# Dense graph attention: the exponents stand in PSUM, TensorE adds the row of shifts, and the keys become the weights

**Profile.** The page is one execution under the profiler, slowest core; times in us unless marked ns, Lnnn a source line. Parts: engine busy times, 40 slices in busy tenths (PEclk is TensorE's granted clock), DMA queues, the critical chain, the costliest instruction groups (busy, mean ns, idle before and its releaser), DMA issues. The chain is left out here.

```text
span 2572.7 us, 43123 instructions
## 1 busy us (share of the span) xinstructions
PE 1945.1 (76%) x12703; PEld 1530.0 (59%) x12710; DVE 1569.1 (61%) x3947; ACT 430.8 (17%) x839; POOL 1430.2 (56%) x1330
## 2 busy tenths in 40 slices
PE   6554599967776668777777777777777776899998
PEld 3242477646776558666556666666556665556665
DVE  8878477458888798568545864486439653212222
ACT  0220132144443600010001000100010001212221
POOL 3777677636665767647773777377736773000000
PEclk8555799975555789888877887789778977899999
DMA  3000000210000112212121221211224221000000
GB/s 117 1 1 2 12 10 10 110 37 1 0 1 14 41 47 53 49 43 53 53 52 38 53 53 53 39 52 53 54 38 149 53 54 25 8 0 0 0 0 10
DMA packets 56397, 92.59 MB, mean 36 GB/s; under 512 B 25917, under 2 KB 40361, under 8 KB 55498
## 3 DMA queue, kind: packets, MB, share of 16 engines
q0 software_dynamic: 40768, 63.28, 10.7%
q1 hardware_dynamic: 15498, 27.55, 3.0%
HBM read 75.38 MB, written 15.29 MB: 35 GB/s over the span
## 5 line engine op out<-in xcount | busy, mean ns | idle before, releaser
L1571 POOL DMA_INDIRECT arena<-node_rows,idx x894 | 853.5, 955 | 413.9 <-issue 200.2
L1419 PE MATMUL ps<-arena,scratch 128*128 128x145 f32 x3720 | 663.0, 333 | 185.5 <-issue 83.4
L1419 PEld LDWEIGHTS ps<-arena,scratch 128*128 128x128 f32 x3720 | 569.3, 216 | 280.7 <-issue 275.6
L1523 DVE TENSOR_SCALAR scratch<-lane,rec,logits 128x128 f32<-128x128 f32 x1860 | 525.0, 361 | 275.3 <-PE ps L1419 270.3
L1954 PE MATMUL ps<-arena,h_sb 128*128 128x512 f32 (+1 forms) x720 | 256.5, 514 | 0.0
L689 POOL DMA_INDIRECT sorted_edges<-rec,idx x177 | 191.0, 1079 | 80.6 <-issue 52.4
L503 POOL DMA_INDIRECT paired_edges<-attr_part,idx x167 | 175.7, 1052 | 87.5 <-issue 50.3
L1954 PEld LDWEIGHTS ps<-arena,h_sb 128*128 128x128 f32 x720 | 136.3, 191 | 115.4 <-issue 115.2
L1376 PE MATMUL ps<-scratch,arena 128*128 128x80 bf16 x2880 | 155.5, 213 | 47.2 <-DVE scratch L1460 28.1
L1376 PEld LDWEIGHTS ps<-scratch,arena 128*128 x2880 | 139.5, 105 | 62.9 <-issue 56.8
L2040 DVE TENSOR_TENSOR arena<-ps,arena 128x512 f32<-128x512 f32 (+1 forms) x36 | 21.3, 592 | 227.7 <-PE ps L1954 227.7
(11 more groups left out here) (390 smaller groups left out, 2678.7 us busy)
## 6 DMA issues: line engine op xcount, KB each, us to landing
arena<-node_rows,idx POOLq DMA_INDIRECT x930
edge_counts<-arena SPq DMA_DIRECT2D x1, 6400.0 KB, 20.2
arena<-edge_counts SPq DMA_DIRECT2D x1, 6400.0 KB, 19.7
sorted_edges<-rec,idx POOLq DMA_INDIRECT x177
paired_edges<-attr_part,idx POOLq DMA_INDIRECT x167
node_rows<-h_sb SPq DMA_DIRECT2D x12, 192.0 KB, 2.0
sorted_edges<-rec SPq DMA_DIRECT2D x1, 2112.0 KB, 11.0
rec<-sorted_edges SPq DMA_DIRECT2D x1, 2112.0 KB, 8.0
```

The costliest lines, as they stand in the source:

```text
L1419: mm = pe.matmul(g.ps[:, bass.ds(at + hd * g.HEAD, STEP)], hot[:, c % HOTS, hd, :], ring[:, c % SLOTS, :], start=False, stop=True, skip_gr ...
L1523: last = dve.tensor_scalar(hot[:, k, hd, :], g.lane[:], g.rec[:, ch, R_DLO:R_DLO + 1], lg[:, ch, hd:hd + 1], ALU.is_equal, ALU.mult)
L1571: pool.indirect_dma_start(ring[:, ch % SLOTS, 0:D], None, g.table, bass.IndirectOffsetOnAxis(ap=g.idx[:, 0, ch:ch + 1], axis=0)).then_inc( ...
```

**Old kernel.**

| what | us |
|---|---|
| median of 3 runs | 2584.08 |
| lowest and highest | 2575.61, 2584.10 |
| the profiled execution's time | 2574.53 |
| its span | 2572.7 |
| PE busy | 1945.1 (76%) |
| VectorE (DVE) busy | 1569.1 (61%) |
| GpSimd (POOL) busy | 1430.2 (56%) |
| ScalarE (ACT) busy | 430.8 (17%) |

**Task.**

```python
h = jnp.maximum(_layernorm(x, axis=-1), 0.0)
# features = h: (1250, 128); H = 4 heads of f_out = 32
self_idx = jnp.arange(n); src = concat([edge_src, self_idx]); dst = concat([edge_dst, self_idx])
key = (features @ W_w + W_b).reshape(n, h, f_out)
s_dst = jnp.einsum('nhf,hf->nh', key, a_dst)
s_src = jnp.einsum('nhf,hf->nh', key, a_src)
e = leaky_relu(s_dst[dst] + s_src[src] + a_b, negative_slope=0.2)
m = segment_max(e, dst, num_segments=n)
e_exp = jnp.exp(e - m[dst])
denom = segment_sum(e_exp, dst, num_segments=n)
alpha = e_exp / denom[dst]
out = segment_sum(alpha[:, :, None] * key[src], dst, num_segments=n)
x = x + out.reshape(n, h * f_out)
```

**Patch.** The six unit buffers and the GpSimd addition go. ScalarE writes the relu of a unit into three banks of PSUM; two such places (`exponent`) alternate. TensorE adds the row of shifts there: the shifts of a head are split into three bfloat16 parts, turned and spread once a head, and three bfloat16 matmuls over 30 partitions with weights of ones accumulate onto what ScalarE wrote. ScalarE takes the exponential in place in PSUM, and VectorE reads it from there and writes the weights to one of four buffers in SBUF. For the sums the 33 key columns are now TensorE's weights and the 1280 columns of the unit move past them, in three matmuls in place of ten; the sums of a head come out turned, are copied by ScalarE at the head's end, and are turned back by 40 transposes after the last unit. The destination scores of each head are now made as a row by a matmul (eight such rows in place of four, at the start), and the two sets of rows that TensorE and ScalarE made for each head go. Units go in pairs, and VectorE searches 3, 3, 2, 2 and 0 tiles after the five pairs of a head.

```diff
-    BUFS, AHEAD = 6, 2
+    BUFS = 4
...
+    PAIRS = H * T // 2
+    OWN_PAIRS = T // 2
+    LARGEST = (3, 3, 2, 2)
...
     line = flat[:, 0:H * NP].rearrange("p (h n) -> p h n", h=H)
-    second = flat[:, H * NP:(H + 2) * NP].rearrange("p (k n) -> p k n", k=2)
+    own_row = flat[:, H * NP:2 * H * NP].rearrange("p (h n) -> p h n", h=H)
...
     lot = Lot(g.scratch[:].bitcast(BF16))
-    ring = [lot.take([P, NP]), lot.take([P, NP])] + [flat[:, (H + 2 + k) * NP:(H + 3 + k) * NP] for k in range(2)] + [spare[:, 0:NP], g.hT[:]]
+    ring = [lot.take([P, NP]), lot.take([P, NP]), spare[:, 0:NP], g.hT[:]]
     assert len(ring) == BUFS
...
+    thirds = lot.take([P, 3 * T], BF16)
+    spread = [lot.take([P, T, P], BF16), spare[:, NP:NP + NP // 2].bitcast(BF16).rearrange("p (t e) -> p t e", t=T)]
...
+    K0, K1 = HALF, HALF + 3 * T
+    assert K1 <= P
...
-    def units():
-        return [(h, s) for h in range(H) for s in range(T)]
+    def exponent(u):
+        at = u % 2 * 1536
+        return g.ps[:, at:at + NP]
+
+    SUMS = ((bank[6], 0, 0, 512), (bank[6], HALF, 512, 1024), (bank[7], 0, 1024, NP))
+    rest_rows = bank[7][K0:K1, 256:256 + P // 2].bitcast(BF16)
+
+    def unit(u):
+        return divmod(u, T)
+
+    LINES = ((0, 0), (1, 0), (0, 1), (0, 2), (0, 3), (1, 1), (1, 2), (1, 3))
...
-        def node_line(h):
-            if h:
-                pe.wait_ge(q["line_copied"], 3 * h)
+        def node_line(k):
+            kind, h = LINES[k]
+            col = D + h if kind else D + H + h
             for n, (p, e) in enumerate(halves(g)):
-                pe.matmul(bank[4 + n][:, 0:e - p], g.w1x[:, D + H + h:D + H + h + 1].broadcast_to([P, P]), g.hT[:, p:e],
+                if k:
+                    pe.wait_ge(q["line_copied"], 3 * k - 3 + n + 1)
+                pe.matmul(bank[4 + n][:, 0:e - p], g.w1x[:, col:col + 1].broadcast_to([P, P]), g.hT[:, p:e],
...
-        for h in range(1, H):
-            node_line(h)
+        for k in range(1, len(LINES)):
+            node_line(k)
+
+        def turn_rest(h):
+            pe.wait_ge(q["split"], h + 1)
+            pe.transpose(rest_rows, thirds, g.identb[:]).then_inc(q["rest_turned"], 1)
+
+        def add_rest(u):
+            h, s = unit(u)
+            if s == 0:
+                pe.wait_ge(q["rest_spread"], h + 1)
+            pe.wait_ge(q["above"], u + 1)
+            moved = spread[h % 2].rearrange("p t e -> p (t e)")
+            for n, (p, e) in enumerate(halves(g)):
+                mm = pe.matmul(exponent(u)[:, p:e], g.ones16[K0:K1, 0:P], moved[K0:K1, p:e], start=False, stop=True, skip_group_check=True)
+            mm.then_inc(q["added"], 1)
+
+        def sum_keys(u, n):
+            h, s = unit(u)
+            if n == 0:
+                pe.wait_ge(q["weights"], u + 1)
+            if s == 0 and h:
+                pe.wait_ge(q["sums_copied"], 3 * (h - 1) + n + 1)
+            into, row, p, e = SUMS[n]
+            mm = pe.matmul(into[row:row + FX, 0:e - p], keys[:, s, h, :], ring[u % BUFS][:, p:e], start=s == 0, stop=s == T - 1,
+                           skip_group_check=True)
+            if n == 2:
+                mm.then_inc(q["used"], 1)
+
+        pe.wait_ge(q["line_copied"], 3 * len(LINES))
         pe.wait_ge(q["keys_copied"], 3)
-        for b in range(4):
-            pe.matmul(bank[b], g.zerob[:, 0:P], g.zerob[:], start=True, stop=True, skip_group_check=True)
-
...
-        def rows(h, k):
-            pe.wait_ge(q["shifts"], h + 1)
-            if h or k:
-                pe.wait_ge(q["rows_copied"], 6 * h + 3 * k)
-            else:
-                pe.wait_ge(q["line_copied"], 3 * H)
-            col = (own, rest)[k]
-            for n, (p, e) in enumerate(halves(g)):
-                for t in range(p // P, e // P):
-                    mm = pe.matmul(bank[4 + n][:, t * P - p:t * P - p + P], col[:, h, t:t + 1].broadcast_to([P, P]), g.ident[:],
-                                   start=True, stop=True)
-                mm.then_inc(q["rows"], 1)
-        rows(0, 0)
-        rows(0, 1)
-        for u, (h, s) in enumerate(units()):
-            pe.wait_ge(q["weights"], u + 1)
+        for b in range(6):
+            mm = pe.matmul(bank[b], g.zerob[:, 0:P], g.zerob[:], start=True, stop=True, skip_group_check=True)
+        mm.then_inc(q["cleared"], 1)
+        turn_rest(0)
+        add_rest(0)
+        add_rest(1)
+        for k in range(PAIRS + 1):
+            h, own_pair = divmod(k, OWN_PAIRS)
+            if own_pair == OWN_PAIRS - 1 and h < H - 1:
+                turn_rest(h + 1)
+            if k:
+                for n in range(3):
+                    sum_keys(2 * k - 2, n)
+                sum_keys(2 * k - 1, 0)
+            if k < PAIRS - 1:
+                add_rest(2 * k + 2)
+            if k:
+                sum_keys(2 * k - 1, 1)
+            if k < PAIRS - 1:
+                add_rest(2 * k + 3)
+            if k:
+                sum_keys(2 * k - 1, 2)
+        for h in range(H):
+            pe.wait_ge(q["sums_copied"], 3 * (h + 1))
             for t in range(T):
-                mm = pe.matmul(place(t, h), ring[u % BUFS][:, t * P:(t + 1) * P], keys[:, s, h, :], start=False, stop=True,
-                               skip_group_check=True)
-            mm.then_inc(q["used"], 1)
-            if h < H - 1 and s in (T // 2 - 1, T // 2):
-                rows(h + 1, 0 if s < T // 2 else 1)
+                tr = pe.transpose(place(t, h), line[0:FX, h, t * P:(t + 1) * P], g.ident[0:FX, 0:FX])
+        tr.then_inc(q["sums_turned"], 1)
 
     @block.scalar
     def _(act):
-        for h in range(H):
+        for k, (kind, h) in enumerate(LINES):
+            row = (own_row if kind else line)[:, h]
+            if k == 1:
+                act.wait_ge(q["own_bias"], 1)
+            bias = own_bias[:, h:h + 1] if kind else g.bias1[:, D + H + h:D + H + h + 1]
             for n, (p, e) in enumerate(halves(g)):
-                act.wait_ge(q["lines"], 3 * h + n + 1)
-                act.activation(line[:, h, p:e], bank[4 + n][:, 0:e - p], ACT.Identity,
-                               bias=g.bias1[:, D + H + h:D + H + h + 1]).then_inc(q["line_copied"], 1)
-
-        def rows(h, k):
-            row = second[:, h % 2] if k else line[:, h]
-            if k and h >= 2:
-                act.wait_ge(q["shifted"], T * (h - 1))
-            for n, (p, e) in enumerate(halves(g)):
-                act.wait_ge(q["rows"], 6 * h + 3 * k + n + 1)
-                act.copy(row[:, p:e], bank[4 + n][:, 0:e - p]).then_inc(q["rows_copied"], 1)
+                act.wait_ge(q["lines"], 3 * k + n + 1)
+                act.activation(row[:, p:e], bank[4 + n][:, 0:e - p], ACT.Identity, bias=bias).then_inc(q["line_copied"], 1)
+
         def above(u):
-            h, s = units()[u]
-            if s == 0:
-                act.wait_ge(q["rows_copied"], 6 * (h + 1))
-            if u >= BUFS:
-                act.wait_ge(q["used"], u - BUFS + 1)
-            act.activation(ring[u % BUFS], line[:, h], ACT.Relu, scale=0.8, bias=parts[:, 0, s, h:h + 1]).then_inc(q["above"], 1)
-
-        rows(0, 0)
-        rows(0, 1)
-        for u in range(AHEAD):
-            above(u)
-        for u, (h, s) in enumerate(units()):
-            act.wait_ge(q["shifted"], u + 1)
-            act.activation(ring[u % BUFS], ring[u % BUFS], ACT.Exp, bias=parts[:, 1, s, h:h + 1]).then_inc(q["exps"], 1)
-            if h < H - 1 and s in (T // 2 + 1, T // 2 + 2):
-                rows(h + 1, s - T // 2 - 1)
-            if u + AHEAD < H * T:
-                above(u + AHEAD)
-
-    @block.gpsimd
-    def _(pool):
-        for u, (h, s) in enumerate(units()):
-            pool.wait_ge(q["above"], u + 1)
-            if s == 0:
-                pool.wait_ge(q["rows_copied"], 6 * (h + 1))
-            pool.tensor_tensor(ring[u % BUFS], ring[u % BUFS], second[:, h % 2], ALU.add).then_inc(q["shifted"], 1)
+            h, s = unit(u)
+            if u >= 2:
+                act.wait_ge(q["weights"], u - 1)
+            act.activation(exponent(u), own_row[:, h], ACT.Relu, scale=0.8, bias=parts[:, 0, s, h:h + 1]).then_inc(q["above"], 1)
+
+        def raised(u):
+            h, s = unit(u)
+            act.wait_ge(q["added"], u + 1)
+            act.activation(exponent(u), exponent(u), ACT.Exp, bias=parts[:, 1, s, h:h + 1]).then_inc(q["exps"], 1)
+
+        def keep_sums(h):
+            act.wait_ge(q["used"], T * (h + 1))
+            for into, row, p, e in SUMS:
+                act.copy(line[0:FX, h, p:e], into[row:row + FX, 0:e - p]).then_inc(q["sums_copied"], 1)
+
+        act.wait_ge(q["cleared"], 1)
+        above(0)
+        above(1)
+        for k in range(PAIRS):
+            raised(2 * k)
+            raised(2 * k + 1)
+            if k % OWN_PAIRS == 1 and k > OWN_PAIRS:
+                keep_sums(k // OWN_PAIRS - 1)
+            if k < PAIRS - 1:
+                above(2 * k + 2)
+                above(2 * k + 3)
+        keep_sums(H - 1)
 
...
```

(67 more changed lines are left out.)

**Outcome.** Change in run time: -3.8%.

The kernel after takes 2480.95 us (median of 4 runs, 2478.11 to 2485.17), the kernel before 2579.85 us in the same comparison: a ratio of 0.9616, 95% interval 0.9592 to 0.964. That is 98.9 us less; the forecast was 2513 us with 2485 as its lower end. The gain stands almost wholly in the changed stage. From the first search to the first instruction that reads the finished sums, the stage took 807.47 - 546.8 = 260.7 us before and 710.88 - 547.7 = 163.2 us after, 97.5 us less.

What follows compares the result with a forecast made beforehand. The prediction took VectorE and GpSimd, slowing each other, to bound the stage: 145 + 10 + 11 - 6 = 160 us against 234, a gain of about 74, cut to 70. It predicted 2513 us, range 2485 to 2545.

Steps and rivals of the forecast that it cites:

- its short durations: In the stage, without GpSimd: VectorE's weighting at 1.48 us instead of 3.54 in the median, its search at 1.49 us.
- all of it lies on the path: The stage's whole gain, about 74 us, shortens the program, since the next stage waits for the stage's sums.
- the price of a pair of units: In the stage, two units processed together take 6 to 8 us; 20 pairs take 120 to 160, likely 145.
- waiting at the three changes of head: Between the stage's heads, waiting adds about 10 us in all to the time of the 20 pairs.
- the forecast's own prices: Per pair: VectorE 7.5 or 6.0 us with searches, 3.0 us without; ScalarE 5.4; TensorE 4 to 7.4.
- ScalarE's four passes: For each pair of units, ScalarE makes four passes of about 1.36 us, 5.4 us a pair.
- The addition of the shifts on TensorE: In each unit, adding the shifts on TensorE was estimated to cost 0.5 to 1.0 us.
- The end: At the stage's end, three copies and 40 transposes add an estimated 11 us.
- The start: At the stage's start, doing without two sets of rows saves about 6 us.
- the sum had 160: The new stage's time: 145 + 10 + 11 - 6 = 160 us against 234, a gain of about 74.
- unseen waits: For waits not foreseen, a little was taken off the program's gain: 70 us instead of about 74.
- The forecast's way to a slower kernel: Clock low and a pair's steps in turn: about 12 us a pair, stage 255, program about 2605; slower had chance 0.03.

**Why the forecast had the right direction and was too small.**

The main cause of the 98.9 us is that two limits which stood close behind each other went at once: VectorE and GpSimd holding each other up, and TensorE's many short products. With GpSimd's addition left out alone the kernel gained 59.7 us (2521.17 us), and TensorE was then busy for 39.85 of 40 us. With the products turned alone it gained 11.6 us (2569.24 us), and VectorE was still busy for 39.14 of 40 us. With both it gained 82.4 us (2494.36 us), more than the 71.3 us of the two summed. The new kernel's stage is another 13.6 us shorter than with these two parts and nothing else of the change, and 8.6 us of that lie at the start, where TensorE and ScalarE no longer make and copy two sets of rows before the first weighting (VectorE's product of a unit's exponentials with the counts). Read from the stage itself, the 97.5 us by which it became shorter are 8.8 us from the first search to the first weighting (30.9 to 22.1), 85.1 us from there to the end of the last weighting (221.0 to 135.9) and 3.7 us at the end (8.9 to 5.2).

These are the windows of the new kernel's four heads, from each head's first weighting to the next's, the last one to the end of the last weighting (length; busy time of TensorE, its weight loads, VectorE, ScalarE and GpSimd; granted clock). Only the first three have searches for the next head's largest scores on VectorE:

```profile
569.76:604.85 35.09, 26.03 (x74) 6.28 (x74) 31.75 (x41) 25.82 (x20) 0.00 (x0) 0.79 0.00 1
604.85:641.38 36.53, 30.18 (x95) 7.75 (x94) 31.84 (x40) 27.10 (x23) 0.00 (x0) 0.88 0.00 0
641.38:676.69 35.31, 27.26 (x90) 6.97 (x88) 31.84 (x41) 27.22 (x23) 0.00 (x0) 0.93 0.00 1
676.69:705.68 28.99, 26.89 (x93) 7.44 (x93) 14.66 (x10) 23.13 (x20) 0.00 (x0) 0.91 0.00 0
```

- That VectorE would fall to its short durations without GpSimd was right. Weighting and search take 1.48 and 1.49 us; before, they took up to 4.17 and 4.19 us beside an addition. With a GpSimd addition put back beside each unit of the new kernel, the searches that met an addition rose to 3.9 to 4.1 us, and the program took 2532.82 us. The Trainium skill, in "SBUF — State Buffer", section "Who interferes with whom", says that a VectorE instruction with two SBUF inputs contends with a GpSimd instruction that reads SBUF, and one with at most one SBUF input, outside its two-port performance modes, does not. This case agrees: the weighting, which now reads one operand from PSUM, stayed at 1.48 us beside the same additions.
- That all of it lies on the path was right: the stage became 97.5 us shorter and the program 98.9 us.
- The step that failed is the price of a pair of units, "likely 145" us for 20 pairs "plus about 10 for waiting at the three changes of head". From first to last weighting the stage took 135.9 us, those changes included. VectorE's waits for exponentials at the three changes come to 9.3 us (2.14 and 1.35, 2.14, 2.14 and 1.51), about the 10 set down; so the 20 pairs took some 127 us, 18 less than the 145. By the forecast's own prices VectorE and ScalarE alone come to 3 x 30 + 27 = 117 us. What stood on top, 28 us, it did not itemise; its reasons were TensorE at the low clock of the old stage, up to 7.4 us a pair, and waits for the two places in PSUM. In the three heads with searches VectorE was the limit, not TensorE: it was busy for 31.8 us of the 35.1, 36.5 and 35.3 us that they took, against 30 us in the forecast's own prices. TensorE was busy for 26.0 to 30.2 us of them, at a granted clock of 0.79 in the first and 0.88 and 0.93 in the next two. The last head took 29.0 us, with 14.7 us of work for VectorE: its last pairs came 5.5 us apart, about ScalarE's four passes (5.4 us in the forecast), its first two took 8.3 and 6.8 us.
- The addition of the shifts on TensorE was priced at 0.5 to 1.0 us a unit, from no row. A unit's three matmuls took 0.71 us where the clock was high and 1.24 us where it was low. TensorE was not the limit of the searching heads, so this changed little.
- The end was mis-sized too: it was given "an estimated 11 us" for three copies and 40 transposes, while from the last weighting to the first read of the sums it took 5.2 us, the 40 transposes 2.67 us of it. The old kernel had 8.9 us there, the products of its last two units, so the end became shorter.
- The start was about right: a saving of about 6 us was set down. The forecast counted the stage from the old kernel's first GpSimd addition, at 573.3 us; with the 0.9 us taken off by which the searches began later, the new kernel's first weighting comes 4.4 us before that point. The three terms together, 4.4 us off the start, 135.9 and 5.2, give 137 us where the sum had 160; this is the 23 us that the forecast lacked. The few microseconds that it took off for unseen waits went the wrong way as well.
- The forecast's way to a slower kernel, a pair's steps in turn at the low clock in about 12 us, did not come about: by the rows above a pair took some 6.4 us, with the engines' work on it overlapped.

The forecast saw TensorE nearly full in the old kernel's last head, but not that with VectorE's work shortened it would be the limit throughout, had its products stayed as they were. With the old products put into the new kernel, it took 2566.72 us: TensorE was busy for 38.8 to 40 of 40 us at a granted clock of 0.50. A unit's products are then 20 records of 33 columns, each behind a load of 128 x 128 weights, 4.46 us in all at that clock. Turned, they are six records of up to 512 columns, 2.77 us at the low clock and 1.48 at the high. In the last head of the old kernel these 4.46 us a unit stood beside additions of 4.14 us, a distance of a third of a microsecond.

One thing is open. In the few places where the clock was high the old products took 2.3 to 2.5 us a unit, and the shifts take 0.71 us there; two such units, about 6.4 us, would fit into the 7 us of a pair. How much of the turned products' worth is less work, and how much is that TensorE was granted a higher clock with them, no run separates. An estimate from the rows at the low clock alone: the old products with the shifts need 2 x (4.46 + 1.24) = 11.4 us a pair, the turned ones 2 x (2.77 + 1.24) = 8.0, so at that clock the turned products would still have been above the 7 us of a pair.

**What to carry to other kernels.**

Where two engines are each nearly full in a stage, taking work from one shows only the distance to the other (59.7 and 11.6 us alone here, 82.4 us together); price the second limit from its own rows at the clock of that stretch before adding up a gain. In this stage a GpSimd operation on SBUF was paid for by VectorE's operations with two SBUF operands beside it (3.9 to 4.1 us in place of 1.49), so such a cost is to be looked for there; the operation with one operand in PSUM stayed at 1.48 us. In a product with few columns, try the small operand as the weights and let the long one move: here that took a unit's products from 4.46 to 2.77 us at the low clock.

**What the runs showed of the hardware.**

A busy TensorE need not have a high clock. With 33 columns moving past 128 x 128 float32 weights it was busy for 38.8 to 40 of every 40 us at 0.50 (1.2 GHz) for two hundred microseconds; with up to 512 columns moving past 33, busy for 27 of 35 us, it was granted 0.94. In the old kernel with GpSimd's addition left out the clock changed between two units' products. Its timeline on TensorE (L1650 products, L1642 rows):

```profile
642.62 4.46 PE L1650 MATMUL ps<-scratch,arena 128*128 128x33 f32 x20
646.88 4.14 PE L1642 MATMUL ps<-ident,scratch 128*128 128x128 f32 x20
650.86 2.32 PE L1650 MATMUL ps<-scratch,arena 128*128 128x33 f32 x20
```

The same 20 records took 4.46 us before a set of rows of 128 columns, at a granted clock of 0.50 (642.7 to 646.8 us), and 2.32 us right behind it, at 1.00 (651 to 653 us).

A VectorE and a GpSimd operation side by side cost nearly the sum of their times alone: 2.89 + 1.48 = 4.37 us, and in the old kernel the addition took 4.14 us in the median and the weighting up to 4.17. The weights' loads differ by type and shape: a load of 128 x 128 float32 took 190 to 338 ns in the old products, one of 33 columns 106 to 181 ns in the new. The Trainium skill, in "TensorE: Matmul & The Clock Gate", section "Weight-path perf modes — Fast Weight Load (FWL) and DoubleRow", says that the fast load of 128 weights is not had for FP32. This case agrees as far as it shows: in the next stage of the kernel before, a bfloat16 load of 128 x 128 took 105 ns in the mean and a float32 one of the same size 211 ns; that the fast load is the reason, and not float32's doubled bytes, no run shows.
